# Laying quantization scales along the free axis through scratch rows in device memory

### What is the reference?

```python
def _qlinear(qx, scale_x, scale, W, idx, out_idx=None):
    Wr = W[:, idx]
    w_scale = jnp.max(jnp.abs(Wr), axis=1, keepdims=True) / FP8_MAX
    qw = _fp8(Wr / w_scale)
    y = qx * scale_x @ (qw * w_scale).T * scale
...
g = _qlinear(qx, sx, sc, w_gate, up_reorder_index, out_idx=down_reorder_index)
u = _qlinear(qx, sx, sc, w_up, up_reorder_index, out_idx=down_reorder_index)
t = jax.nn.silu(g) * u
y = _qlinear(qt, st, sct, w_down, down_reorder_index)
```

### What does the change do?

The scales are written to two scratch tensors in device memory, with elements of 4 bytes that go to their places in a row, and each row is then read back, broadcast to all 128 partitions. All of it is issued on the queue of SyncE, behind the load of Wo1: gate, up, then down, with a wait for each store ahead of its load. The products, the copies from PSUM, and the waits of TensorE for those copies are gone; VectorE waits for the transfers.

```diff
+        lines = nc.dram_tensor("lines", (2, I1), F32, kind="Internal").ap()
+        down_lines = nc.dram_tensor("down_lines", (2, D), F32, kind="Internal").ap()
...
+                def row8(n):
+                    scale = (ws8[:, 0, :], ws8u)[n]
+                    whole = P * (R1 - 1)
+                    sp.wait_ge(wi8_ready, n + 1)
+                    sp.dma_start(lines[n, 0:whole].rearrange("(r p) -> p r", p=P), scale[:, 0:R1 - 1], allow_slow_non_contiguous=True).then_inc(wrow_stored, 16)
+                    sp.dma_start(lines[n, whole:I1].rearrange("(p a) -> p a", a=1), scale[0:ROWS1[-1], R1 - 1:R1], allow_slow_non_contiguous=True).then_inc(wrow_stored, 16)
+                    sp.wait_ge(wrow_stored, 32 * (n + 1))
+                    sp.dma_start(wrow[:, n, :], lines[n:n + 1, :].to_broadcast([P, I1])).then_inc(wrow_ready, 16)
+
+                row8(0)
+                row8(1)
+                sp.wait_ge(wd8_ready, 1)
+                sp.dma_start(down_lines.rearrange("n (c p) -> p n c", p=P), wd8[:, :, :], allow_slow_non_contiguous=True).then_inc(wdrow_stored, 16)
+                sp.wait_ge(wdrow_stored, 16)
+                sp.dma_start(wdrow[:, :, :].rearrange("p n d -> p (n d)"), down_lines.rearrange("n d -> (n d)").rearrange("(a n) -> a n", a=1).to_broadcast([P, 2 * D])).then_inc(wdrow_ready, 16)
...
                     if n == 2:
-                        dve.wait_ge(wdrow_ready, 1)
+                        dve.wait_ge(wdrow_ready, 16)
                         link(v.tensor_tensor(W8[2][:, :, :], W8[2][:, :, :], wdrow[:, 1, :].unsqueeze(1).to_broadcast([P, R1, D]), ALU.mult))
...
-                rows8(0)
                 table(4, ACT.Sqrt)
...
-                down_scales8()
-                rows8(1)
                 table(5, ACT.Exp)
...
                 turn_down8()
+                down0(0)
+
                 pe.wait_ge(v1_ready, 2)
-                spread8(0)
-                down0(0)
-
-                pe.wait_ge(wrow_ready, 1)
                 for n in range(2, 4):
                     values1(n)
                 turn_quantized_hidden0(1)
                 keep_warm(6, 2)
                 down0(1)
-                pe.wait_ge(x2_ready, 1)
-                spread_down8()
-                spread8(1)
                 pe.wait_ge(x2_ready, TILES)
...
                 for n in range(H1 // 2):
-                    if n == 1:
-
-                        pe.wait_ge(wdrow_ready, 1)
                     queries1(n)
                     if n == 2:
 
                         pe.wait_ge(v1_ready, 4)
-                        pe.wait_ge(wrow_ready, 2)
```

More of the change, by code:

```diff
@@ L81 @@
 HALF1 = I1 // 2
-WROW_BANKS = (2, 6)
 WT8_BANKS = ((5, 6), (7, 4))
@@ L295, in program @@
             sem(n) for n in ("oh_ready", "wd_sel", "cnt8_made", "none_ready", "sel8_ready", "cnt82_made", "cnt82_ready", "ohc_ready", "wdp_made", "wdp_ready"))
[L296 to L299, removed]
+        colmax_ready, wdT_made, wd8_ready, wdrow_stored, wdrow_ready = (
+            sem(n) for n in ("colmax_ready", "wdT_made", "wd8_ready", "wdrow_stored", "wdrow_ready"))
+        wT8_made, wT8_ready, wrow_stored, wrow_ready = (
+            sem(n) for n in ("wT8_made", "wT8_ready", "wrow_stored", "wrow_ready"))
         q1_ready, q1T_made, q1T_ready, sx_ready, gate1_made, up1_made, g1_ready, silu1_ready, u1_ready, t1_ready = (
@@ L709, in gate1 @@
                     dve.wait_ge(gate1_made, t + 1)
-                    dve.wait_ge(wrow_ready, 1)
+                    dve.wait_ge(wrow_ready, 16)
                     v.scalar_tensor_tensor(halves(g1[:, t, :]), banks(4 * t, 2, 0, HALF1), sx[:, t:t + 1], halves(wrow[:, 0, :]),
@@ L715, in up1 @@
                     dve.wait_ge(up1_made, t + 1)
-                    dve.wait_ge(wrow_ready, 2)
+                    dve.wait_ge(wrow_ready, 32)
                     v.scalar_tensor_tensor(halves(u1[:, t, :]), banks(4 * t + 2, 2, 0, HALF1), sx[:, t:t + 1], halves(wrow[:, 1, :]),
@@ L1021, in down_gathered @@
                     s.activation(flat(WdP[:, 2 * b:2 * b + 2, :]), bank(4 + b), ACT.Copy).then_inc(wdp_ready, 1)
-                def down_scales8():
-                    act.wait_ge(wdrow_made, 1)
-                    s.activation(flat(wdrow[:, :, :]), bank(1), ACT.Copy).then_inc(wdrow_ready, 1)
                 def turned8(n, c):
@@ L1029, in turned8 @@
                     s.activation(WT8[:, n, c, :], bank(WT8_BANKS[n][c])[:, 0:HALF1].bitcast(BF16), ACT.Copy).then_inc(wT8_ready, 1)
[L1031 to L1036, removed]
                 def quantized_turned1(t):
@@ L1431, in turn_down8 @@
                     last.then_inc(wdT_made, 1)
[L1433 to L1438, removed]
                 def turn8(n, c):
@@ L1444, in turn8 @@
                     last.then_inc(wT8_made, 1)
[L1446 to L1456, removed]
                 def turn_quantized1(t):
```

### What does the profiler show before the change?

One profiled execution on the slowest core, in us unless ns is written; L12 is line 12 of the kernel. 1 busy time (PEld: TensorE's weight loads), 2 busy tenths in 40 slices (PEclk: granted clock), 3 DMA queues, 4 the chain that ended last, 5 costly groups with the idle time before them and its releaser, 6 DMA issues.

```text
span 181.9 us, 3082 instructions; the slowest of 8 cores (177.2 to 181.9 us)
## 1 busy us (share of the span) xinstructions
PE 154.3 (85%) x1208; PEld 113.3 (62%) x1213; DVE 129.2 (71%) x278; ACT 97.9 (54%) x174; POOL 58.2 (32%) x48
## 2 busy tenths in 40 slices
PE   6497788979899688954998999997999999989492
PEld 2263565546677447724867788876899888835241
DVE  3648998967368999999746999970079317499932
ACT  3429877746565989806447744358442224715110
POOL 8103039999000699997000000000000000204630
PEclk9969999988969999996599999999999999999969
DMA  5769999900799100000000000000000000000000
GB/s 146 137 67 294 335 270 299 285 26 0 243 282 360 42 4 0 0 0 0 0 4 2 0 0 4 0 0 0 4 0 0 0 4 0 0 2 0 0 29 29
DMA packets 9359, 13.03 MB, mean 72 GB/s; under 512 B 1090, under 2 KB 8066, under 8 KB 9090
## 3 DMA queue, kind: packets, MB, share of 16 engines
q1 hardware_dynamic: 8930, 12.46, 24.3%
q10 hardware_dynamic: 416, 0.39, 0.6%
HBM read 12.59 MB, written 0.26 MB: 71 GB/s over the span
## 4 chain that ended last, share of the span: by engine, by line
PE 57%; DVE 24%; ACT 7%; issue 4%; DMA 3%; POOL 2%; SPq 1%; ACTq 0%
PE psum L1325 8%; PE psum L1378 6%; PE psum L1348 4%; PE psum L1363 4%; DMA ident<-in_ident 3%; PE psum L1232 3%; PE psum L1454 2%; PE psum L1423 2%; PE psum L1385 2%; DVE ternary L550 2%; DVE ws L652 2%; PE psum L1240 2%; PE psum L1488 2%; DVE colmax L679 2%; PE psum L1303 2%
## 5 line engine op out<-in xcount | busy, mean ns | idle before, releaser
L422 POOL TENSOR_TENSOR ternary<-ternary 128x704 f32<-128x704 f32 x1 | 1.7, 1676 | 72.9 <-DVE ternary L717 72.9
L1385 PE MATMUL psum<-warm,onesb 128*128 128x512 bf16 x70 | 20.2, 428 | 2.0 <-POOL eps L369 1.6
L397 POOL TENSOR_SCALAR turned<-small,idxf 128x768 bf16<-128x768 f32 x6 | 13.1, 2208 | 8.2 <-DVE heads L500 8.2
L1325 PE MATMUL psum<-xnT,Wq 128*128 128x256 f32 x64 | 14.8, 384 | 0.6 <-ACT xnT L895 0.6
L891 ACT ACT_TABLE_LOAD x11 | 14.1, 1283 | 1.9 <-issue 1.8
L418 POOL TENSOR_SCALAR turned<-turned,cnt 128x768 bf16<-128x768 bf16 x6 | 15.1, 2538 | 0.0
L1378 PE MATMUL psum<-heads,work 128*128 128x256 f32 x64 | 15.0, 380 | 0.0
L1385 PEld LDWEIGHTS psum<-warm,onesb 128*128 128x128 bf16 x75 | 7.5, 109 | 10.5 <-issue 3.5
L1325 PEld LDWEIGHTS psum<-xnT,Wq 128*128 128x128 f32 x64 | 11.8, 190 | 2.5 <-issue 0.8
L1378 PEld LDWEIGHTS psum<-heads,work 128*128 128x128 f32 x64 | 11.7, 190 | 1.3
L1001 ACT ACTIVATE work<-psum 128x512 f32<-128x512 f32 x8 | 4.6, 596 | 13.5 <-PE psum L1371 13.5
(11 more groups left out here) (250 smaller groups left out, 385.9 us busy)
## 6 DMA issues: line engine op xcount, KB each, us to landing
Wq<-in_Wq SPq DMA_DIRECT2D x1, 2048.0 KB, 10.9
heads<-in_Wo SPq DMA_DIRECT2D x1, 2048.0 KB, 16.4
ternary<-in_Wg0T SPq DMA_DIRECT2D x1, 1024.0 KB, 14.4
ternary<-in_Wu0T SPq DMA_DIRECT2D x1, 1024.0 KB, 18.6
ternary<-in_Wd0T SPq DMA_DIRECT2D x1, 1024.0 KB, 21.6
Wg<-in_Wg SPq DMA_DIRECT2D x1, 640.0 KB, 10.3
Wu<-in_Wu SPq DMA_DIRECT2D x1, 640.0 KB, 8.7
Wd<-in_Wd1T SPq DMA_DIRECT2D x1, 640.0 KB, 6.8
```

Of the source, the lines that this page charges most:

```text
L397: p.tensor_scalar(OH[:, r, :], iota[:, :], idxf[:, DC + r:DC + r + 1], None, ALU.is_equal).then_inc(oh_ready, 1)
L1325: last = mm(bank(n % 2)[:, D * i:D * (i + 1)], Wq1[:, c, HD1 * h:HD1 * (h + 1)], xnT[:, c, :, :].rearrange("p t n -> p (t n)"), start=(c = ...
L1385: mm(bank(b), onesb[:, :], warm[:, :], start=True, stop=True)
```

### How fast was the old version?

| what | us |
|---|---|
| time, median of 3 runs | 183.3 (182.65 to 184.9) |
| span of the profiled execution (slowest core) | 181.9 |
| spans of the 8 cores | 177.2 to 181.9 |
| TensorE busy | 154.3 |
| VectorE busy | 129.2 |
| ScalarE busy | 97.9 |
| GpSimd busy | 58.2 |

### What happened to the run time?

New time over old: 1.203, so slower.

The changed kernel takes 219.3 us (median of 4, 218.8 to 220.6), the kernel before 183.0 us beside it (182.6 to 184.9): a ratio of 1.203, 95% interval 1.194 to 1.211. It is slower by 36.3 us; 182.0 us had been forecast, with a range up to 184.8.

What follows compares the result with a forecast made beforehand. TensorE and VectorE, taking turns, were taken to set the end: 183.3 - 3.1 (products on the path) + 1.0 (low clock) + 0.6 (later copy) = 181.8 us, taken as 182.0 us, range 180.2 to 184.8.

Steps and rivals of the forecast that it cites:

- That the change acts on TensorE's and VectorE's chain, and that the down row is its one new wait: Where the change acts, TensorE and VectorE take turns setting the end; the new wait is VectorE's for the down row.
- That the gate and up rows have over 80 us and cost nothing: Transfers of the gate and up scale rows: over 80 us of time available, so no cost to the kernel.
- About 7 us for a store of 512 small elements and a load of 256 KB: Down row's trip through memory, wait included: about 7 us of 8.7 us available, so VectorE starts near 97 us.
- The strongest way to end slower, a store of 8 us and an end at 185.5 us: Down row's 4-byte store takes some 8 us, row lands near 101 us, VectorE 2.7 us late, end about 185.5 us.
- 1.3 us earlier at the queries from the missing products: Start of the second attention's queries on TensorE: about 1.3 us earlier, as not all 2.88 us of gate products comes back.
- That this gain reaches the end: After the queries' earlier start, VectorE also starts some 1.3 us earlier and follows TensorE; the kernel ends at 182.0 us.
- a longer low clock: TensorE, left with gaps where the products were, may keep the low granted clock longer; no size given.

### Why was the prediction wrong?

The main cause: the kernel is 36 us slower because VectorE waits for the down row. Through device memory the row takes 41 to 47 us from the reciprocal that completes the scales to VectorE's use; with products and a copy it was used after 8 to 9 us. With the down row alone made by products again and the gate and up rows still going through memory, the kernel took 183.6 and 183.9 us, beside 182.5 for the kernel before. The trip is slow because each store writes 512 or 704 elements of 4 bytes side by side. Stored as 128 pieces of 16 or 24 bytes, by the same queue in the same order, they gave a kernel of 181.9 us. (In that kernel the scales stand in another order in the row, and nothing puts them right.)

Point by point:

- *That the change acts on TensorE's and VectorE's chain, and that the down row is its one new wait*: right. VectorE waits 39.8 us there, and the kernel with that row alone made by products again is within about 1 us of the kernel before.
- *That the gate and up rows have over 80 us and cost nothing*: this step failed. It is true of their use, not of their transfers. SyncE stores and loads gate, then up, then down, and waits for each store. With the down row alone by transfers VectorE started at 109 to 111 us; with gate and up ahead of it at 128 to 132 us. About 20 of the 34 us by which VectorE is late come with them: I had looked at when a row is used, not at what stands behind it in the queue. The order of the queue costs this only because the stores are slow: with the stores in 128 pieces and the same order VectorE started at 92 to 97 us.
- *About 7 us for a store of 512 small elements and a load of 256 KB*: this is the step that failed first, and the one above rests on the same price of a store. It was sized by the load of X (256 KB, 3.2 us) and of the positions (2 KB, 3.5 us), which are both reads from device memory; no row of the trace before shows 4-byte writes to it. Alone on the queue the two transfers took 21 to 24 us, the store 8.2 to 19.1 us of it and the load 5.2 to 15.8 us. With the same 512 writes 64 bytes apart the store took 1.9 to 2.8 us and a load 3.1 to 4.2 us; the estimate of 7 us fits a store whose writes don't lie side by side.
- *The strongest way to end slower, a store of 8 us and an end at 185.5 us*: the right mechanism, and for the first core of three of the four pairs even the right size (8.2 to 8.5 us). It missed that the eight cores store at the same time. Stores in a pair of cores ended one after the other, the second 15 us or more behind its issue, and the first core's load waited with it.
- *1.3 us earlier at the queries from the missing products*: right in direction, too large. From the first gate scales to the first query the cores took 30.4 us in the changed kernel in place of 30.9, and 29.8 us with the gate and up products gone and the down products kept.
- *That this gain reaches the end*: wrong. With the gate and up products gone and the down products kept, the granted clock fell to its lower level on four of eight cores as the queries began. TensorE had gaps before that on these cores, but also on cores that kept the clock, so what decides is open. The four spent 22.0 us from the first query to the last in place of 20.5. The slowest core is one of them, and the time stayed at 183.6 to 183.9 us. I had named a longer low clock only in passing, without a price.

### What carries over to other kernels?

A column of scales on partitions that is stored as a row of single 4-byte elements is confirmed late in device memory: over 6 us behind the last packet for the gate scales here. Storing whole pieces of a partition, or laying the elements apart, made the store quick here; neither run gave a finished kernel, since the pieces leave the row in another order, and what a load of the spread elements costs was not measured. Look for a row of that very kind of write before you size it. A transfer with a late use can still be early in a queue: whoever issues it and waits holds up whatever is behind it, so the one that is needed first should go first or by another queue (not tried here). And with eight cores in the same program, each memory they share gets the same burst at nearly the same moment: ask for the price of two.

### What did the runs show of the hardware that I had not expected?

- A store of 512 writes of 4 bytes lands in 7.8 us at the least side by side, 2.6 to 4.1 us at 16 bytes apart, 1.9 to 2.8 us at 64 bytes apart. All packets of the gate store (704 writes) are through within 3 us of its issue; it is confirmed after 9.4 us.
- With the down row alone by transfers, the stores of cores 0 and 1, 2 and 3, 4 and 5, 6 and 7 end one after the other: 8.3 and 19.1 us in the pair 3 and 2, 8.5 and 15.7 us in the pair 0 and 1.
- While the neighbour's store was pending, a broadcast load of 256 KB ran at 8 to 9 GB/s, then at 48. When it read another tensor, it was slow on two cores (13.7 and 13.8 us) and quick on two (3.2 and 4.3 us). Why is open.
- Without the gate and up products TensorE's granted clock fell from 1.00 to about 0.50 as the queries began on four cores (22.0 to 22.1 us of queries) and not on the other four (20.3 to 20.4 us), from the same program. In the kernel with the stores in 128 pieces, where the down products are gone too, seven of eight cores spent 21.8 to 22.7 us on the queries and one 20.3, in an execution of 185.5 us.
